# Four-layer graph network on one core: the running sum of the second layer kept in DRAM, and the closing MLP in groups of four tiles

### What is the reference?

```python
h = jnp.maximum(_layernorm(x), 0.0); x = x + L0(h, adj)   # 16-head graph attention
h = jnp.maximum(_layernorm(x), 0.0); x = x + L1(h, adj)   # "nucleus" layer
h = jnp.maximum(_layernorm(x), 0.0); x = x + L2(h, adj)   # dot-product attention
h = jnp.maximum(_layernorm(x), 0.0); x = x + L3(h, adj)   # 8-head graph attention and MLP

# L1: N = 2048 rows, D = 512 columns, 2 steps
for s in range(2):
    A = nucleus_softmax(Xa @ W1 @ W2 @ (Xa @ W3).T)   # keeps the top 0.9 of each row
    Xf = R @ Xf                                       # R: (adj + I), rows normalised
    Xa = A @ Xa
    Z = Z + (Xf @ U1s[s] + Xa @ U2s[s])
Y = X + Z                                             # then a layer norm

# the MLP that ends L3
out = relu(elu(heads) @ W1.T + b1); out = relu(out @ W2.T + b2)
out = relu(out @ W3.T + b3);        out = out @ W4.T + b4
```

### What was edited?

The nucleus keeps one array `y` in DRAM. SyncE first stores X there; ScalarE copies a tile's sum from PSUM to `ys` (`move_z`), and a transfer on GpSimd's queue with an add as its operation puts it on `y` (`add_z`). VectorE's `sum_y`, its stores and its loads are gone. Post-processing runs two tiles behind (`BEHIND`) where it ran three behind; it begins after six blocks of R's product, and the order at the end of each step is new. The MLP works on groups of four tiles, its first three products with 512 columns; its weights and half of x are loaded in the attention ahead of it, once the last head's values are gathered.

```diff
+            if load_next:
+                sp.wait_ge(v_ready, H)
+                load_next(sp)
...
-    ys = core.take(D)
-    xfs = [core.take(D), core.take(D), core.take(D, m.w + 2 * KD * W2N + N)]
+    xfs = [core.take(D), core.take(D)]
+    ys = [core.take(D), core.take(D, m.w + 2 * KD * W2N + N)]
...
-    BEHIND = 3
-    xf_tile = lambda g: xfs[g % 3][:, :]
+    BEHIND = 2
+    xf_tile = lambda g: xfs[g % 2][:, :]
...
-            def store_y(g):
-                sp.wait_ge(y_ready, g + 1)
-                sp.dma_start(y_drams[g // T][g % T, :, :], ys[:, :]).then_inc(y_stored, 16)
-
-            def load_y(g):
-                sp.wait_ge(y_stored, g * 16)
-                sp.dma_start(ys[:, :], y_drams[0][g % T, :, :]).then_inc(y_loaded, 16)
...
+            sp.dma_start(y_dram.rearrange("t p d -> p t d"), XA[:, :, :]).then_inc(y_begun, 16)
...
+            def add_z(g):
+                pool.wait_ge(z_moved, g + 1)
+                if g >= T:
+                    pool.wait_ge(y_added[g % 2], g // 2 * 16)
+                pool.dma_start(y_dram[g % T, :, :], ys[g % 2][:, :], accum_op=ALU.add).then_inc(y_added[g % 2], 16)
+
             for g in range(2 * T):
                 adj = adjs[g // T]
+                if g == BEHIND + 1:
+                    pool.wait_ge(y_begun, 16)
+                if g > BEHIND:
+                    add_z(g - BEHIND - 1)
...
+                r_product(g, 0, 6)
                 if i >= BEHIND:
                     post_turn(j, 0)
                     post_turn(j, 1)
-                r_product(g, 0, 12)
+                r_product(g, 6, 12)
...
-            post(g - 3)
-            post(g - 2)
-            r_product(g, 0, 8)
+            post_turn(g - 2, 0)
+            post_turn(g - 2, 1)
+            r_product(g, 0, 4)
             turn(g - 1, (0, 1))
+            r_product(g, 4, 6)
+            turn(g - 1, (2, 3))
+            post_sum(g - 2)
+            a_product(g - 1)
+            r_product(g, 6, 8)
+            post_turn(g - 1, 0)
+            post_turn(g - 1, 1)
             r_product(g, 8, 10)
-            turn(g - 1, (2, 3))
+            turn(g, (0, 1))
             r_product(g, 10, 12)
-            a_product(g - 1)
-            post(g - 1)
-            turn(g, (0, 1))
-            r_product(g, 12, 14)
             turn(g, (2, 3))
-            r_product(g, 14, T)
+            post_sum(g - 1)
+            r_product(g, 12, T)
             a_product(g)
-            post(g)
+            post_turn(g, 0)
+            post_turn(g, 1)
+            post_sum(g)
...
-            def sum_y(g):
-                dve.wait_ge(z_done, g + 1)
-                if g >= T:
-                    dve.wait_ge(y_loaded, (g - T) * 16 + 16)
-                elif g:
-                    dve.wait_ge(y_stored, g * 16)
-                nc.vector.tensor_tensor(ys[:, :], zbank(g), ys[:, :] if g >= T else XA[:, g], ALU.add).then_inc(y_ready, 1)
...
+            def move_z(g):
+                act.wait_ge(z_done, g + 1)
+                if g >= 2:
+                    act.wait_ge(y_added[g % 2], g // 2 * 16)
+                nc.scalar.activation(ys[g % 2][:, :], zbank(g), ACT.Copy).then_inc(z_moved, 1)
...
+                    if n == 6 and i >= BEHIND:
+                        move_z(j)
...
-                    if n == 2 and i >= BEHIND:
+                    if n == 3 and i >= BEHIND:
...
-def mlp_out(core, m, hid, x_dram, w, b, out_dram):
+class MlpInputs:
+    def __init__(self, core, m, x_dram, w, b):
+        self.x_dram, self.w, self.b = x_dram, w, b
...
+    def load_weights(self, sp):
+        for dst, src in zip((self.W1, self.W2, self.W3, self.W4), self.w):
+            sp.dma_start(dst[:, :, :], src).then_inc(self.w_in, 16)
+        for dst, src in zip((self.b1, self.b2, self.b3, self.b4), self.b):
+            sp.dma_start(dst[:, :], src).then_inc(self.w_in, 16)
+        self.load_x(sp, 0)
+    def load_x(self, sp, half):
+        rows_ = slice(half * T // 2, (half + 1) * T // 2)
+        sp.dma_start(self.X[half][:, :, :], self.x_dram[rows_, :, :].rearrange("t p d -> p t d")).then_inc(self.x_in[half], 16)
...
+def mlp_out(core, m, hid, ins, out_dram):
...
+    G = 4
+    NB = T // G
...
+            low(0)
+            low(1)
+            for t in tiles_of(0):
+                high(t)
+                low(t + 2)
+                if t:
+                    move(t - 1)
+            move(G - 1)
+            for t in tiles_of(1):
+                high(t)
+                if t + 2 < 2 * G:
+                    low(t + 2)
+            dve.wait_ge(ins.w_in, 16 * 8)
+            for c in range(NB):
+                for t in tiles_of(c):
+                    if c + 1 < NB:
+                        move(t + G)
+                    if c + 2 < NB:
+                        low(t + 2 * G)
+                        if t % G:
+                            high(t + 2 * G - 1)
+                    bias(t)
+                if c + 2 < NB:
+                    high((c + 3) * G - 1)
+                for t in tiles_of(c):
+                    out(t)
...
+            for t in range(2 * G):
+                exps(t)
+            act.wait_ge(ins.w_in, 16 * 8)
+            for c in range(NB):
+                later = c + 2 < NB
+                move(0, c, 0)
+                move(0, c, 1)
+                if later:
+                    exps((c + 2) * G)
+                move(1, c, 0)
+                if later:
+                    exps((c + 2) * G + 1)
+                    exps((c + 2) * G + 2)
+                move(2, c, 0)
+                move(2, c, 1)
+                if later:
+                    exps((c + 2) * G + 3)
...
+            def first(c):
+                pe.wait_ge(ht_ready, (c + 1) * G)
+                for n in range(D1 // P):
+                    if c:
+                        pe.wait_ge(moved[0], 2 * c)
+                    accumulate(nc, core.bank(2 + n), [(ins.W1[:, k, n * P:(n + 1) * P], hT[:, c % 2, k]) for k in range(KD)]) \
+                        .then_inc(done[0], 1)
+            def second(c):
+                pe.wait_ge(moved[0], 2 * c + 2)
+                if c:
+                    pe.wait_ge(moved[2], 2 * c)
+                accumulate(nc, core.bank(4), [(ins.W2[:, k], o1[:, k]) for k in range(D1 // P)]).then_inc(done[1], 1)
+            def third(c):
+                pe.wait_ge(moved[1], c + 1)
+                for n in range(D3 // P):
+                    accumulate(nc, core.bank(5 - n), [(ins.W3[:, k, n * P:(n + 1) * P], o2[:, k]) for k in range(D2 // P)]) \
+                        .then_inc(done[2], 1)
+            def fourth(t):
+                pe.wait_ge(moved[2], 2 * (t // G + 1))
+                if t >= 2:
+                    pe.wait_ge(o_ready, t - 1)
+                accumulate(nc, core.bank(6 + t % 2), [(o3[:, k, t % G * P:(t % G + 1) * P], ins.W4[:, k])
+                                                      for k in range(D3 // P)]).then_inc(done[3], 1)
+            for t in tiles_of(0):
+                turn(t)
+            pe.wait_ge(ins.w_in, 16 * 8)
+            for c in range(NB - 1):
+                first(c)
+                turn((c + 1) * G)
+                turn((c + 1) * G + 1)
+                second(c)
+                turn((c + 1) * G + 2)
+                third(c)
+                turn((c + 1) * G + 3)
+                for t in tiles_of(c)[:2 if c == NB - 2 else G]:
+                    fourth(t)
...
+            first(NB - 1)
+            fourth(T - G - 2)
+            second(NB - 1)
+            fourth(T - G - 1)
+            third(NB - 1)
+            for t in tiles_of(NB - 1):
+                fourth(t)
```

More of the change, by code:

```diff
@@ L181, in setup @@
     nc = core.nc
-    s = core.sem("identity_ready")
+    s = core.sem("identitz_moved")
     with nc.Block() as block:
@@ L979, in nucleus_steps @@
     x_in = [sem(f"xa_loaded{c}") for c in range(QUARTERS)]
-    xf_stored = [sem(f"xf_stored{u}") for u in range(3)]
-    p_done, ht_ready, kq_done, kq_moved, z_done, y_ready = (sem(n) for n in (
-        "post_turned", "post_hT", "keys", "keys_moved", "z", "y"))
+    xf_stored = [sem(f"xf_stored{u}") for u in range(2)]
+    p_done, ht_ready, kq_done, kq_moved, z_done, z_moved = (sem(n) for n in (
+        "post_turned", "post_hT", "keys", "keys_moved", "z", "z_moved"))
     G = 4
@@ L1061, in _ @@
             store_xf(END)
-            for u in range(3):
-                sp.wait_ge(xf_stored[u], 16 * len(range(u, T, 3)))
+            for u in range(2):
+                sp.wait_ge(xf_stored[u], 16 * T // 2)
             sp.dma_start(XF[:, :, :], xf_dram.rearrange("t p d -> p t d")).then_inc(f_in, 16)
-            store_y(END - 1)
             sp.wait_ge(m_done, T)
-            for c in range(QUARTERS - 1):
+            sp.wait_ge(y_begun, 16)
+            for c in range(QUARTERS):
                 load_xa(c)
-            store_y(END)
-            load_xa(QUARTERS - 1)
             sp.wait_ge(z_done, T)
             load_u(1)
[L1073 to L1085, removed]
```

(154 more changed lines are left out.)

90 lines of the change are left out of this document (10 added, 80 removed).

### What does the profiler show before the change?

One profiled execution on the slowest core, in us unless ns is written; L12 is line 12 of the kernel. 1 busy time (PEld: TensorE's weight loads), 2 busy tenths in 40 slices (PEclk: granted clock), 3 DMA queues, 4 the chain that ended last, 5 costly groups with the idle time before them and its releaser, 6 DMA issues. The chain is left out here.

```text
span 3577.2 us, 40346 instructions
## 1 busy us (share of the span) xinstructions
PE 3187.1 (89%) x14944; PEld 1373.3 (38%) x15000; DVE 2657.6 (74%) x3718; ACT 2104.2 (59%) x2265; POOL 543.4 (15%) x274
## 2 busy tenths in 40 slices
PE   7799989887799999886999998869999998899978
PEld 3222222353344444433444444424444443222226
DVE  4699999676999999859999999363333324488854
ACT  2577777446899999438989996132111112477743
POOL 1267766240000000000000000020000000011100
PEclk9899999896899999998999999979999999999989
DMA  6100000212111111132111111120011105000011
GB/s 159 38 36 23 35 35 23 77 56 57 21 32 31 30 30 30 33 109 65 30 36 36 42 47 35 44 106 30 35 44 44 44 33 118 25 25 23 23 65 47
DMA packets 120341, 165.80 MB, mean 46 GB/s; under 512 B 38713, under 2 KB 72377, under 8 KB 115065
## 3 DMA queue, kind: packets, MB, share of 16 engines
q1 hardware_dynamic: 82576, 138.91, 11.3%
q0 software_dynamic: 37632, 25.17, 4.8%
HBM read 158.36 MB, written 30.87 MB: 53 GB/s over the span
## 5 line engine op out<-in xcount | busy, mean ns | idle before, releaser
L204 PE MATMUL banks<-arena 128*128 128x512 f32 (+5 forms) x3024 | 950.8, 467 | 51.7 <-DVE arena L1985 13.6
L650 PE MATMUL banks<-arena 128*32 128x512 f32 x7168 | 810.1, 599 | 64.6 <-DVE arena L529 45.1
L204 PEld LDWEIGHTS banks<-arena 128*128 128x128 f32 (+3 forms) x3024 | 455.8, 175 | 497.9 <-issue 433.8
L1336 DVE SCALAR_TENSOR_TENSOR arena<-arena 128x2048 bf16<-128x2048 f32 x272 | 641.7, 2359 | 1.1
L1473 ACT ACTIVATE arena<-arena 128x2048 uint8<-128x2048 f32 x240 | 480.1, 2000 | 141.8 <-DVE arena L1354 84.7
L1478 ACT ACTIVATE arena<-arena 128x2048 int8<-128x2048 f32 x240 | 478.7, 1994 | 0.0
L1176 PE MATMUL banks<-arena 128*128 128x512 f32 x1024 | 447.5, 595 | 14.8 <-ACT arena L1493 14.8
L650 PEld LDWEIGHTS banks<-arena 128*32 128x32 f32 x7168 | 206.8, 110 | 634.2 <-issue 385.9
L394 ACT ACTIVATE banks<-arena 128x1024 f32<-128x1024 f32 x330 | 369.1, 1119 | 123.9 <-DVE arena L529 120.3
L1127 PE MATMUL banks<-arena 128*128 128x512 bf16 (+1 forms) x1248 | 415.4, 484 | 2.9 <-issue 1.2
L529 DVE SCALAR_TENSOR_TENSOR arena<-banks,arena 128x1024 f32<-128x1024 f32 x330 | 387.9, 1217 | 12.9 <-PE banks L650 0.8
(11 more groups left out here) (172 smaller groups left out, 2655.3 us busy)
## 6 DMA issues: line engine op xcount, KB each, us to landing
arena<-adjT POOLq DMA_DIRECT2D x48, 512.0 KB, 14.3
arena<-c SPq DMA_DIRECT2D x24, 1024.0 KB, 4.6
arena<-adjT SPq DMA_DIRECT2D x16, 1024.0 KB, 6.3
arena<-adj SPq DMA_DIRECT2D x16, 1024.0 KB, 5.0
arena<-x SPq DMA_DIRECT2D x11, 1024.0 KB, 13.5
x<-arena SPq DMA_DIRECT2D x32, 256.0 KB, 2.0
y<-arena SPq DMA_DIRECT2D x32, 256.0 KB, 3.6
arena<-y SPq DMA_DIRECT2D x17, 256.0 KB, 2.6
```

What stands on the lines that cost most here:

```text
L204: last = nc.tensor.matmul(out, lhsT, rhs, start=(n == 0), stop=(n == len(pairs) - 1))
L650: last = nc.tensor.matmul(sums(par, b)[i * Q:(i + 1) * Q, :], Vs[:, par, jt, b * Q:(b + 1) * Q], tile_[:, i * BANK:(i + 1) * BANK], start= ...
L1336: return own.put(nc.vector.scalar_tensor_tensor(masked[:, :], Es[u][:, :], tables[u][:, PLUS, h:h + 1], Es[u][:, :], ALU.is_gt, ALU.mult, ...
```

### How fast was the old version?

| | before |
|---|---|
| median of 3 runs | 3580.5 us (3578.45 to 3581.01) |
| profiled execution | 3579.06 us, span 3577.2 us |
| PE / DVE / ACT / POOL busy | 89% / 74% / 59% / 15% of the span |
| mean granted TensorE clock | 0.957 of full speed |

### Faster or slower?

New time over old: 0.9919, so faster.

| | before | after |
|---|---|---|
| median | 3580.76 us (3578.45 to 3582.2) | 3550.27 us (3548.69 to 3556.69) |
| ratio to before, 95% interval | | 0.9919 (0.9903 to 0.9935) |
| profiled execution | 3579.06 us, span 3577.2 | 3556.69 us, span 3554.9 |
| first nucleus cut to the first statistics behind the nucleus | 1444.2 us | 1432.2 us |
| from there to the MLP's first instruction on VectorE | 1124.1 us | 1127.8 us |

The kernel became 30.5 us faster. The execution that was profiled took 6.4 us more than the median; its start was 3.7 us later before the nucleus began, and the stages between nucleus and MLP, which the change leaves alone but for the MLP's early loads, took 3.7 us more. In the two stages that changed it shows 12.0 and 17.7 us less.

What follows compares the result with a forecast made beforehand. It held VectorE and TensorE nearly full in nucleus rounds, TensorE's order limiting the gain. Nucleus 15 us (8 + 9 - 2) and MLP 22 (10 + 9 + 3) gave 3580.5 - 37 = 3543.5 us; predicted 3543, range 3520 to 3563.

Steps and rivals of the forecast that it cites:

- The start of the MLP: MLP: weights and half of x come during attention, so the 17.0 us wait goes; turning four tiles costs 7: 10 us.
- The wide matmuls: MLP: 48 matmuls of 512 columns cost 42 us where the 128-column ones kept TensorE busy 51.1: 9 us.
- fewer hand-overs: MLP: gives about 3 us, after VectorE's longer queue ahead of its output adds has taken some back.
- The steady rounds of the nucleus: Nucleus: moving the sum to ScalarE frees VectorE; perhaps 0.3 us a round gets through, about 8 us over 27 rounds.
- TensorE's full order: Nucleus rounds: TensorE, nearly full, lets only perhaps 0.3 us a round of VectorE's freed time through.
- 0.69 us for the copy: Nucleus rounds: ScalarE's copy of the sum priced by a 0.69 us copy of the same size.
- The ends of the steps: Second nucleus step's tail: two blocks behind instead of three takes one block's post-processing out, about 9 us.
- VectorE's 13.56 us of waiting: Second nucleus step's tail: VectorE sat 13.56 us until TensorE turned a block; part of the about 9 us term.
- The way out: Nucleus end: the last transfer that adds in DRAM ends later than the store did, an estimated 2 us lost.
- The strongest way to a slower kernel: Nucleus and MLP: delayed large products, late adding transfers and output adds holding TensorE give about 3592 us; slower 0.03.
- delay of the large product: Nucleus, slower case: the copy on ScalarE delays each large product on TensorE by 0.6 us.
- The fear for the MLP's output adds: MLP, slower case: the output adds on VectorE hold TensorE in each group; no separate size given.

### Why was the prediction right, and where its steps were off?

The prediction said 3543 us (3520 to 3563), with 15 us from the nucleus and 22 from the MLP; measured were 3550.3 us, about 13 and 17.5. With the new MLP alone the kernel took 0.9951 of the time before, 17.5 us less, and with the new nucleus alone 0.9964, 12.9 us less. The main cause of the gain is the MLP's new order: its turns no longer stand behind the loads, so its first product begins 11.4 us earlier.

**The start of the MLP: right in size, wrong in cause.** The prediction took the 17.0 us that VectorE waited for x off because the loads come earlier, less 7 us until four tiles are turned: 10 us. From VectorE's first MLP instruction to the first product it was 21.07 us and is 9.71, so 11.4. But with the loads put back to the MLP's beginning the first product still began after 9.71 us. So the step that failed is the early loads as the cause. What gave the time is that the wait for weights and x no longer stands ahead of the turns: PE's timeline of before has the first turns only after the weights, the first product only after x:

```profile
3464.85 1.96 PE L2047 MATMUL banks<-arena 128*128 128x128 f32 x8 [11.81 <-DMA arena<-L_b]
3476.33 6.12 PE L204 MATMUL banks<-arena 128*128 128x128 f32 x36 [9.52 <-DVE arena L1985]
...
3489.83 4.29 PE L204 MATMUL banks<-arena 128*128 128x128 f32 x36 [0.58 <-DVE arena L1985]
...
3501.48 4.29 PE L204 MATMUL banks<-arena 128*128 128x128 f32 x36 [0.58 <-DVE arena L1985]
```

and that of the changed kernel turns at once, wants the weights for the first product and x only behind that:

```profile
3453.08 1.12 PE L2073 MATMUL banks<-arena 128*128 128x128 f32 x4 [4.28 <-DVE arena L1991]
...
3460.46 10.06 PE L204 MATMUL banks<-arena 128*128 128x512 f32 x16 [0.87 <-DVE arena L1995]
3470.36 1.04 PE L2073 MATMUL banks<-arena 128*128 128x128 f32 x8
...
3482.29 10.54 PE L204 MATMUL banks<-arena 128*128 128x512 f32 x24 [0.50 <-DVE arena L2005]
3492.66 1.04 PE L2073 MATMUL banks<-arena 128*128 128x128 f32 x8
```

With the late loads the weights landed some 2 us ahead of the end of the 9.7 us that VectorE, ScalarE and TensorE need for four tiles, and no engine waited for x, which landed after them. No run has the early loads with the old order, so what they would have given there is not shown.

**The wide matmuls: 12 us said, 6.4 found.** From the first product to the end the MLP took 100.87 us and takes 94.44. The prediction gave 9 us to the price of the matmuls and 3 to fewer hand-overs. For the price it compared 51.1 us of busy time for 192 narrow matmuls, 0.266 us each, with 0.876 us for a wide one of four times the columns. Busy time was the wrong number: it holds the slow start, where the first 36 records took 6.12 us, and short products as well as long rows. In the timelines above the later 36 records, 18 narrow matmuls in a row, take 4.29 us, 0.238 us each; 24 records, 12 wide ones, take 10.54 us, 0.220 us for each 128 columns. So a narrow matmul in a row lost 8%, not a fifth. At these prices 192 narrow and 48 wide ones differ by 3.6 us, an estimate, where the sum had 9; the rest of the 6.4 is close to its 3 for hand-overs. Four tiles go from two periods of 11.65 us to one of 22.30: 1.0 us for each group. The first products also began at the lower clock, before and after: TensorE was busy for 1.96 of the 21 us ahead of them before, and for 4.46 of the 8 us ahead after. The windows by stretch (columns: busy time of PE, PEld, DVE, ACT and POOL, granted clock, DMA share, GB/s) show it before:

```profile
3455.00:3476.00 21.00, 1.96 (x8) 1.57 (x8) 3.32 (x7) 1.15 (x2) 0.00 (x0) 0.53 0.77 275
3476.00:3485.00 9.00, 8.31 (x49) 7.71 (x50) 4.29 (x9) 3.93 (x12) 0.00 (x0) 0.77 0.00 0
```

and after, where the granted clock was 0.50 of full speed, that is 1.2 of 2.4 GHz, in the first five microseconds or so of the first product. That product took 10.06 us, where sixteen such records of the last sum in the nucleus take 7.13 us at a granted clock of 1.00:

```profile
3452.00:3460.00 8.00, 4.46 (x16) 2.86 (x16) 7.59 (x16) 2.88 (x5) 0.00 (x0) 0.55 0.73 260
3460.00:3465.00 5.00, 4.54 (x6) 1.99 (x7) 4.86 (x11) 1.26 (x2) 0.00 (x0) 0.50 0.00 0
```

**The steady rounds of the nucleus: right size, wrong engine.** The prediction gave 0.3 us a round and held TensorE's full order for the limit. The rounds fell by 0.25 and 0.40 us. VectorE's chain is what a round follows: with the copy put on VectorE, at the place of the old add, the rounds were 41.93 and 41.95 us, the 41.91 and 41.94 of before. It got rid of 0.60 us a round, since the operation behind the add began 0.60 us after it in DVE's timeline of before:

```profile
1880.81 0.69 DVE L1398 TENSOR_TENSOR arena<-banks,arena 128x512 f32<-128x512 f32 x1
1881.41 2.28 DVE L1313 TENSOR_REDUCE arena<-banks 128x1 f32<-128x2048 f32 x1
```

Of these, 0.2 us a round of the second step and 0.35 of the first came back through ScalarE. DVE's timeline of the changed kernel: a cut, the last halving, whose operation at L1349 begins 0.26 us after the one before it has begun, and the next cut:

```profile
1845.14 2.35 DVE L1362 SCALAR_TENSOR_TENSOR arena<-arena 128x2048 f32<-128x2048 f32 x1
...
1885.86 0.16 DVE L1343 SCALAR_TENSOR_TENSOR arena<-arena 128x3 f32<-128x3 f32 x1
1886.12 0.16 DVE L1349 SCALAR_TENSOR_TENSOR arena<-arena 128x1 f32<-128x1 f32 x1
...
1886.69 2.35 DVE L1362 SCALAR_TENSOR_TENSOR arena<-arena 128x2048 f32<-128x2048 f32 x1
```

ScalarE's timeline over the same round: its last wait for VectorE, the copy, and the end of the sign pass that L1349 needs. From the wait to the end it has no gap, and the copy of 0.58 us is part of it:

```profile
1871.66 2.00 ACT L1455 ACTIVATE arena<-arena 128x2048 uint8<-128x2048 f32 x1 [1.25 <-DVE arena L1353]
...
1878.58 0.58 ACT L1501 ACTIVATE arena<-banks 128x512 f32<-128x512 f32 x1
...
1885.88 0.21 ACT L1460 ACTIVATION_READ_ACCUMULATOR arena<-arena 128x1 f32 x1
```

The end at 1886.09 us is what L1349 waited for. With ScalarE copying only half the columns, 0.37 us, the rounds were 41.45 and 41.35 us, and the last is what VectorE's chain alone would allow, 41.94 less 0.60. So the limit was ScalarE's answer to VectorE; TensorE had room. In the first step it was the same wait and a longer one: L1349 began 0.41 us after the operation before it with the whole copy, 0.20 with half of it, and 0.08 in the second step with half of it, where it did not wait. DVE's timeline of the changed kernel names ScalarE's sign pass there:

```profile
1146.38 0.16 DVE L1349 SCALAR_TENSOR_TENSOR arena<-arena 128x1 f32<-128x1 f32 x1 [0.24 <-ACT arena L1460]
```

The Trainium skill, "VectorE: DVE Perf Modes", section "The TRN2 errata — SBUF-src ops pay a fixed extra latency per instruction", gives a ScalarE operation from PSUM to SBUF 172 cycles plus one for each element of a row at 1.2 GHz: 570 ns for 512 columns and 357 for 256, as estimates. The traces agree, with 0.58 and 0.37 us in the second step. The prediction's 0.69 us for the copy came from one of the same size with a scale for each row.

**The ends of the steps: 9 us said, 7.4 found, and one not counted.** The prediction put the gain on one tile's post-processing less behind the second step and on VectorE's 13.56 us of waiting. The first is right: from tile 29's cut to the last sum it was 137.75 us and is 130.36. With TensorE's old order put back there it was 128.41, so the shorter tail gave 9.3 us, the size that was said, and the new order, which the sum did not price, took 2.0 of it back. The wait was no loss: with the old order VectorE waited 5.53 us again and the kernel took 0.9907 of the time before, no more than the change's 0.9919. The same shortening at the end of the first step, 5.3 us with the switch to the second, was not in the sum. It made up for the rounds, whose gain over both steps is 4.6 us in the trace and not 8, so that the nucleus came out near its 15 us in part by luck.

**The way out: 2 us said, 5.0 found.** The 2 us stood in the prediction without a row behind them. From the last sum's add or copy to the next stage's first load it was 7.38 us and is 12.36. The adding transfer landed 4.1 us after its issue, the plain store 2.0 us. The other 3 us lie between its landing and the next stage; no run isolates them. The Trainium skill, "DMA: Bandwidth & Descriptors", section "SWDGE vs HWDGE vs iDMA", says that a transfer that adds can only be issued from GpSimd, so SyncE's queue was not to be had. The section "Anatomy of one DMA — SWDGE (gpsimd) path" of that page of the Trainium skill fits 2.0 us plus 1 us for each 436 KB on GpSimd's queue, an estimate of 2.6 us for these 256 KB. The trace has 4.1 us for the transfer that adds, and no run here shows a plain one of this size on that queue.

**The strongest way to a slower kernel** named in the prediction, 3592 us, did not come. Its delay of the large product did come, in the first step, where the product's wait went from 0.97 to 1.46 us, as PE's timelines of before and of the changed kernel show:

```profile
1012.73 14.00 PE L1176 MATMUL banks<-arena 128*128 128x512 f32 x32 [0.97 <-ACT arena L1493]
```

```profile
1017.47 14.00 PE L1173 MATMUL banks<-arena 128*128 128x512 f32 x32 [1.46 <-ACT arena L1475]
```

The rounds there fell by 0.25 us all the same, so TensorE had that time to spare. In the second step the wait went from 0.56 to 0.49 us. What the copy's place did cost lay on VectorE's side: half of the copy was worth 0.2 us a round. The fear for the MLP's output adds showed as waits of 0.50 us in the first two groups.

### What carries over to other kernels?

Before moving a load forward, see which instruction waits for it and whether that wait can stand later: here the order was worth 11 us, and with that order the earlier load nothing. When work is moved to an engine with idle time, follow what the first engine waits for from it: ScalarE was 59% busy, and its copy still came back to VectorE in part, because it lay in a stretch without a gap. Price a matmul by a run of them without gaps at full clock, not by a group's busy time: here that took a term of 9 us down to 3.6.

### What was not expected of the hardware?

The stretch between the two nucleus steps (tile 15's cut to tile 16's) varied from trace to trace with the same instructions, and the longer ones had the lower granted clock: 118.15 us at 0.93 of full speed in one, 121.16 and 119.78 us at 0.90 in others. At the end of the nucleus a transfer that adds in DRAM took 4.1 us to land where a store of the same 256 KB took 2.0. Over both steps, beside the other loads, the medians lay closer: 3.9 us for the adding ones of the changed kernel and 3.6 for the stores of before.
